# Four fused attention and feed-forward layers: block ends, gathers of the mixtures of experts, their return and the inversion of their slots

**Trace summary.** The page is one execution under the profiler, slowest core; times in us unless marked ns, Lnnn a source line. Parts: engine busy times, 40 slices in busy tenths (PEclk is TensorE's granted clock), DMA queues, the critical chain, the costliest instruction groups (busy, mean ns, idle before and its releaser), DMA issues. The chain is left out here.

```text
span 1636.3 us, 29488 instructions
## 1 busy us (share of the span) xinstructions
PE 1359.6 (83%) x9286; PEld 1069.0 (65%) x9287; DVE 1039.3 (64%) x2785; ACT 761.6 (47%) x1808; POOL 505.0 (31%) x538
## 2 busy tenths in 40 slices
PE   4977999999999999999998789369575598359992
PEld 3754777877787777887776548347352376349991
DVE  4455776767767777777764664479777698623223
ACT  1304565556655566555653234037386265123330
POOL 3232222222222222332321217336421245066320
PEclk9987999999999999999998699789885799669996
DMA  8000000000000000000003435350100000122104
GB/s 309 17 1 0 2 1 1 0 1 0 0 27 29 7 2 0 0 0 0 1 1 137 176 123 165 134 211 2 40 1 0 6 1 1 52 81 73 41 30 158
DMA packets 29276, 74.96 MB, mean 46 GB/s; under 512 B 7799, under 2 KB 13192, under 8 KB 27388
## 3 DMA queue, kind: packets, MB, share of 16 engines
q1 hardware_dynamic: 22364, 55.67, 9.2%
q0 software_dynamic: 6816, 18.14, 3.6%
HBM read 54.44 MB, written 20.88 MB: 46 GB/s over the span
## 5 line engine op out<-in xcount | busy, mean ns | idle before, releaser
L1082 PE MATMUL banks<-l_ffn_in_wqkv,l_ffn_hT 128*128 128x512 f32 x384 | 181.7, 610 | 0.8 <-ACT l_ffn_hT L1246 0.8
L1165 PE MATMUL banks<-l_ffn_h2T,l_ffn_in_w 128*128 128x128 f32 x1408 | 175.8, 277 | 0.0
L1165 PEld LDWEIGHTS banks<-l_ffn_h2T,l_ffn_in_w 128*128 128x128 f32 x1408 | 167.1, 192 | 7.5 <-issue 5.8
L1268 ACT ACTIVATE l_ffn_work<-l_ffn_work,l_ffn_att_bias 128x256 f32<-128x256 f32 x256 | 126.4, 495 | 71.7 <-DVE l_ffn_att_bias L1419 71.7
L1297 ACT ACTIVATE l_ffn_gate<-banks,l_ffn_layer_cols 128x128 f32<-128x128 f32 x160 | 51.9, 365 | 185.2 <-PE banks L1165 170.1
L1082 PEld LDWEIGHTS banks<-l_ffn_in_wqkv,l_ffn_hT 128*128 128x128 f32 x384 | 69.2, 193 | 75.7 <-issue 74.5
L1031 POOL TENSOR_TENSOR l_ffn_rden_wide<-l_ffn_att_rden,ones 128x512 f32<-128x512 f32 x32 | 33.3, 1041 | 255.0 <-DVE l_ffn_att_rden L1430 255.0
L1173 PE MATMUL banks<-l_ffn_in_w,l_ffn_ff 128*128 128x256 f32 (+1 forms) x384 | 104.5, 388 | 0.0
L2410 DVE COPY l_plan_c_all<-l_ffn_in_w 128x1024 f32 x39 | 30.8, 790 | 100.9 <-PE banks L2344 88.3
L2861 POOL TENSOR_TENSOR L__probs<-L__probs,L__rec 128x1024 f32<-128x1024 f32 x32 | 60.9, 1903 | 98.7 <-DVE L__rec L2821 98.7
L1305 ACT ACT_TABLE_LOAD x68 | 87.2, 1283 | 1.2
(11 more groups left out here) (438 smaller groups left out, 3365.2 us busy)
## 6 DMA issues: line engine op xcount, KB each, us to landing
l_plan_rows<-l_plan_pairs SPq DMA_DIRECT2D x16, 512.0 KB, 8.0
l_ffn_in_w<-in_L_w SPq DMA_DIRECT2D x2, 4096.0 KB, 17.6
l_ffn_in_down<-in_L_down SPq DMA_DIRECT2D x1, 4096.0 KB, 13.0
l_plan_pairs<-l_plan_rows SPq DMA_DIRECT2D x4, 1024.0 KB, 7.0
l_plan_table<-l_plan_rows SPq DMA_DIRECT2D x8, 512.0 KB, 2.8
l_ffn_in_wqkv<-in_L_wqkv SPq DMA_DIRECT2D x1, 3072.0 KB, 11.6
l_ffn_in_w<-in_L_w SPq DMA_DIRECT2D x4, 640.0 KB, 12.4
x_res<-in_x SPq DMA_DIRECT2D x4, 512.0 KB, 5.4
```

What stands on the lines that cost most here:

```text
L1082: mm = pe.matmul(ps[:, (Q, K, V)[n], :], hT[:, m.b, m.odd, ch, 1 - ch:P + 1 - ch], wqkv[:, bass.ds(m.layer, 1), ch, n * INNER:(n + 1) * IN ...
L1165: mm = pe.matmul(ps[:, HIDDEN[pair], to:to + P], w1[:, ch, at:at + P], h2T[:, ch, m.b, :], start=(j % 2, n, ch) == (0, 0, 0), stop=ch == D ...
L1268: ex = nc.scalar.activation(work[:, m.b, slot, :], work[:, m.b, slot, :], ACT.Exp, bias=bias[:, m.b, slot:slot + 1], scale=-1.0, accum_out ...
```

**Old kernel.**

| what | value |
|---|---|
| median of 3 runs | 1634.3 us (1633.06 to 1641.83) |
| profiled execution: its own time | 1638.14 us |
| profiled execution: span | 1636.3 us |
| PE busy | 1359.6 us, 83% |
| DVE busy | 1039.3 us, 64% |
| ACT busy | 761.6 us, 47% |
| POOL busy | 505.0 us, 31% |
| granted TensorE clock, mean | 0.914 |
| layer 1's mixture, from its first c_all (927.91) to its last rstd (1075.20) | 147.3 us |
| layer 3's mixture, from its first c_all (1394.09) to the end | 242.2 us |

**Task.**

```python
def moe_layer_1(x, w_router, w_gate, w_down):            # D = 256, hidden 512
    gates = softmax(x @ w_router.T)
    topk_gates, topk_idx = top_k(gates, 2)
    expert_mask = one_hot(topk_idx, 8).sum(axis=1)
    position_in_expert = cumsum(expert_mask, axis=0) - 1
    keep = take_along_axis(expert_mask * (position_in_expert < capacity), topk_idx) > 0
    topk_gates = topk_gates * keep / ((topk_gates * keep).sum() + 1e-6)
    hidden = silu(x @ w_gate.T)
    return sum(combine[:, e] * (hidden @ w_down[e].T) for e in range(8))
def moe_layer_3(x, gate_w, w1, w2):                      # D = 256, hidden 512
    gates, idx = top_k(x @ gate_w, 2); gates = softmax(gates)
    return sum(gates[:, c] * (silu(x @ w1[idx[:, c]]) @ w2[idx[:, c]]) for c in range(2))
```

**Change tried.**

1. Every block is made with `no_gpsimd_drain=True`: GpSimd does not drain at its end. Where a later block reads what GpSimd wrote last, its readers get a wait for GpSimd's semaphore.
2. `own_experts` issues three gathers ahead, then the gather of tile t+3 once row t is copied, and VectorE waits for each tile's gather alone. `shared_hidden_experts` gathers eight tiles ahead, not all 24.
3. `experts_return` of layer 1: ScalarE multiplies the first choice by its gate, GpSimd adds it to x, VectorE adds the second choice and takes the statistics; GpSimd adds eps and takes the power once for two turns.
4. `route`: the tile and row of a slot come from a rounding by the constant MAGIC in place of a comparison with all tile bounds, its difference and its sum; the 0/1 matrices hold two columns (partition, item) and not three; `in_row` is made in two halves, and the matmuls begin after the first.

```diff
-    with nc.Block() as block:
+    with nc.Block(no_gpsimd_drain=True) as block:
...
@@ route
-    place = sb("place", [P, ITEMS, 3, n_tiles], BF16)
+    place = sb("place", [P, ITEMS, 2, n_tiles], BF16)
...
-            p.wait_ge(s.in_tile_ready.sem, s.in_tile_ready.at(0))
-            p.tensor_tensor(place[:, :, 2, :], in_tile[:], const[:, of_choice].unsqueeze(2).broadcast_to((P, ITEMS, n_tiles)), ALU.mult)\
-             .then_inc(s.choice_placed.sem, 1)
...
-            pe.wait_ge(s.placed.sem, s.placed.at(0))
-            pe.wait_ge(s.choice_placed.sem, s.choice_placed.at(0))
             for i in range(ITEMS):
-                mm = pe.matmul(ps[PLACES][:, 0:3 * n_tiles], in_row[:, i, :], place[:, i, :, :].rearrange("p c n -> p (c n)"),
+                if i % (ITEMS // 2) == 0:
+                    pe.wait_ge(s.placed.sem, s.placed.at(0, i // (ITEMS // 2) + 1))
+                mm = pe.matmul(ps[PLACES][:, 0:2 * n_tiles], in_row[:, i, :], place[:, i, :, :].rearrange("p c n -> p (c n)"),
...
-            dve.link(v.tensor_tensor(above[:], slot[:].unsqueeze(2).broadcast_to((P, ITEMS, n_tiles + 1)),
-                                     const[:, of_p][:, 0:n_tiles + 1].unsqueeze(1).broadcast_to((P, ITEMS, n_tiles + 1)), ALU.is_gt))
-            v.tensor_tensor(in_tile[:], above[:, :, 0:n_tiles], above[:, :, 1:], ALU.subtract).then_inc(s.in_tile_ready.sem, 1)
-            dve.link(v.tensor_reduce(high[:], above[:], AX.X, ALU.add))
-            dve.link(v.tensor_scalar(high[:], high[:], -float(P), float(P - 1), ALU.mult, ALU.add))
-            dve.link(v.tensor_tensor(low[:], slot[:], high[:], ALU.add))
-            v.tensor_tensor(in_row[:], low[:].unsqueeze(2).broadcast_to((P, ITEMS, P)),
-                            const[:, to_p].unsqueeze(1).broadcast_to((P, ITEMS, P)), ALU.is_equal)
+            dve.link(v.tensor_scalar(high[:], slot[:], 1.0 / P, (P - 1) / 2.0 / P, ALU.mult, ALU.add))
+            dve.link(v.tensor_scalar(high[:], high[:], MAGIC, None, ALU.add))
+            dve.link(v.tensor_scalar(high[:], high[:], -MAGIC, float(P), ALU.add, ALU.mult))
+            v.scalar_tensor_tensor(low[:], high[:], -1.0, slot[:], ALU.mult, ALU.add)
+            dve.link(v.tensor_tensor(in_tile[:], high[:].unsqueeze(2).broadcast_to((P, ITEMS, n_tiles)),
+                                     const[:, of_p][:, 1:n_tiles + 1].unsqueeze(1).broadcast_to((P, ITEMS, n_tiles)), ALU.is_equal))
             v.tensor_scalar(place[:, :, 0, :], in_tile[:], p_col[:], None, ALU.mult)
-            v.tensor_tensor(place[:, :, 1, :], in_tile[:], const[:, of_item].unsqueeze(2).broadcast_to((P, ITEMS, n_tiles)), ALU.mult)\
-             .then_inc(s.placed.sem, 1)
+            v.tensor_tensor(place[:, :, 1, :], in_tile[:], const[:, of_item].unsqueeze(2).broadcast_to((P, ITEMS, n_tiles)), ALU.mult)
+            for half in range(2):
+                own = slice(half * ITEMS // 2, (half + 1) * ITEMS // 2)
+                v.tensor_tensor(in_row[:, own, :], low[:, own].unsqueeze(2).broadcast_to((P, ITEMS // 2, P)),
+                                const[:, to_p].unsqueeze(1).broadcast_to((P, ITEMS // 2, P)), ALU.is_equal).then_inc(s.placed.sem, 1)
...
-            dve.link(v.tensor_copy(flat(of_slot[:]), ps[PLACES][:, 0:3 * n_tiles]))
+            dve.link(v.tensor_copy(flat(of_slot[:]), ps[PLACES][:, 0:2 * n_tiles]))
+            dve.link(v.tensor_scalar(tile[:], of_slot[:, 1, :], 1.0 / CHOICES, -0.75, ALU.mult, ALU.add))
+            dve.link(v.tensor_scalar(tile[:], tile[:], MAGIC, None, ALU.add))
+            dve.link(v.tensor_scalar(tile[:], tile[:], -MAGIC, 0.0, ALU.add, ALU.max))
...
-HIDDEN_AHEAD = DROPPING_TILES
+HIDDEN_AHEAD = 8
...
@@ own_experts
+            def gather_behind(t):
+                turn, j = divmod(t, WIDTH)
+                if t + WIDTH < n_tiles:
+                    p.wait_ge(s.row_copied.sem, s.row_copied.at(turn, j + 1))
+                    gather(t + WIDTH)
...
             p.wait_ge(plan.table_kept, 16 * PAIRS)
-            for t in range(until[2]):
+            for t in range(WIDTH):
                 gather(t)
+            for t in range(2):
+                gather_behind(t)
             for t in range(n_tiles):
                 turn, j = divmod(t, WIDTH)
+                gather_behind(t + 2)
                 p.wait_ge(s.y_copied.sem, s.y_copied.at(turn, j + 1))
                 p.indirect_dma_start(pairs, bass.IndirectOffsetOnAxis(ap=to_pair[:, t:t + 1], axis=0), y[:, j, :], None,
                                      bounds_check=P * ITEMS - 1, oob_is_err=False).then_inc(scattered[j], 16)
                 if t:
                     landed(t - 1)
-                if until[2] + t < n_tiles:
-                    gather(until[2] + t)
             landed(n_tiles - 1)
...
             def copy_row(m):
                 v.wait_ge(s.rowT_psum.sem, s.rowT_psum.at(m.turn, m.k - WIDTH))
+                v.wait_ge(gathered[m.j], m.turn * 16 + 16)
...
-            pipeline(v, dve, turns, WIDTH, Slots, first, step, cuts, wait_rows)
+            v.wait_ge(plan.table_kept, 16 * PAIRS)
+            pipeline(v, dve, turns, WIDTH, Slots, first, step)
@@ experts_return, with statistics
+            def first_choice(t):
+                p.wait_ge(s.gate_ready.sem, s.gate_ready.at(t))
+                x = by_batch(e.x[:])[:, :, t, :]
+                p.tensor_tensor(x, of_choice(t, 0), x, ALU.add).then_inc(s.bias_added.sem, 1)
...
+                for t in range(TILES):
+                    if t + 1 < TILES:
+                        first_choice(t + 1)
+                    if t % 2:
+                        rstd(t // 2)
...
+                        gated = nc.scalar.activation(back[:, i, :], back[:, i, :], ACT.Copy, scale=plan.weights[:, i:i + 1])
+                    gated.then_inc(s.gate_ready.sem, 1)
...
-                for c in range(CHOICES):
+                if with_stats:
+                    v.wait_ge(s.bias_added.sem, s.bias_added.at(t))
+                for c in range(1 if with_stats else 0, CHOICES):
...
-                    dve.link(mv)
-                    v.tensor_tensor(e.mean_var[:, t::TILES, :], e.mean_var[:, t::TILES, :],
-                                    e.zero_eps[:].unsqueeze(1).broadcast_to((P, BATCH, 2)), ALU.add).then_inc(s.ln_var.sem, 1)
+                    mv.then_inc(s.ln_var.sem, 1)
```

More of the change, by code:

```diff
@@ L710, in first @@
                 def first(one, two, three):
+                    v.wait_ge(s.ln_rstd.sem, s.ln_rstd.base)
                     normal(one)
@@ L775, in _ @@
             def _(pe):
+                pe.wait_ge(s.cT_kept.sem, s.cT_kept.base)
                 turned_maximum_pe(e, pe, top[:], gtop_row[:], BATCH, 2)
@@ L940, in l0_ffn @@
         begin(8, s.pT_act, s.pT_dve)
+        prepared = s.ln_rstd.base
         begin(4, s.ln_var, s.ln_rstd)
@@ L1307, in first @@
                 def first(new):
+                    a.wait_ge(s.ln_rstd.sem, prepared)
                     copy_hT(new)
@@ L1492, in first @@
                 def first(new):
+                    v.wait_ge(s.ln_rstd.sem, prepared)
                     take_y(new)
@@ L1727, in expert_constants @@
 def expert_constants():
-    rows = [np.arange(MAX_TILES + 1) * P, np.arange(P), np.arange(ITEMS) // CHOICES, np.arange(EXPERTS) * CAPACITY_TILES * P,
-            np.arange(ITEMS) % CHOICES + 1]
+    rows = [np.arange(MAX_TILES + 1) * P, np.arange(P) - (P - 1), np.arange(ITEMS) + 1, np.arange(EXPERTS) * CAPACITY_TILES * P]
     at = np.cumsum([0] + [len(r) for r in rows])
@@ L1780, in route @@
     const, p_col, tri32 = given.const, given.p_col, given.tri32
-    _, (of_p, to_p, of_item, of_base, of_choice) = expert_constants()
+    _, (of_p, to_p, of_item, of_base) = expert_constants()
     c_all, weights, rows = plan.c_all, plan.weights, plan.rows
@@ L1807, in route @@
     slot = sb("slot", [P, ITEMS])
-    above = sb("above", [P, ITEMS, n_tiles + 1])
     in_tile = sb("in_tile", [P, ITEMS, n_tiles], BF16)
@@ L1811, in route @@
     low = sb("low", [P, ITEMS])
-    place = sb("place", [P, ITEMS, 3, n_tiles], BF16)
-    of_slot = sb("of_slot", [P, 3, n_tiles])
+    place = sb("place", [P, ITEMS, 2, n_tiles], BF16)
+    of_slot = sb("of_slot", [P, 2, n_tiles])
+    tile = sb("tile", [P, n_tiles])
     empty = sb("empty", [P, n_tiles])
@@ L1826, in route @@
     begin(PAIRS, s.cT_psum, s.cT_ready)
-    begin(1, s.ones_set, s.logits_psum, s.max_ready, s.probs_ready, s.routed, s.sums_psum, s.in_tile_ready, s.choice_placed, s.placed, s.prep_psum)
-    with nc.Block() as block:
+    begin(1, s.ones_set, s.logits_psum, s.max_ready, s.probs_ready, s.routed, s.sums_psum, s.prep_psum)
+    begin(2, s.placed)
+    with nc.Block(no_gpsimd_drain=True) as block:
         @block.sync
@@ L2018, in _ @@
             v.wait_ge(s.prep_psum.sem, s.prep_psum.at(0))
-            dve.link(v.tensor_copy(flat(of_slot[:]), ps[PLACES][:, 0:3 * n_tiles]))
[L2020 to L2023, removed]
```

(66 more changed lines are left out.)

**Effect.** Run time went down by 1.8%.

The kernel takes 1605.94 us (median of 8 runs, 1602.01 to 1610.72) against 1634.4 us before (8 runs). The ratio is 0.9819, with a 95% interval of 0.98 to 0.9838: 28.5 us less. The profiled execution of the changed kernel took 1605.13 us, its span is 1603.1 us.

The account below looks back on a forecast made before the run. In the two mixtures one engine's chain at a time (VectorE, GpSimd with its DMAs, TensorE) was taken to set the end. Terms 4.5 + 6 + 2.5 + 5.5 + 6.5 + 1 = 26 us; shaded to 1610 us, range 1600 to 1621.

Parts of the forecast that it names:

- The drain: From the last scatter to the return's first load: without GpSimd's drain, 3.5 us less in layer 3, 2 us in layer 1.
- the ends of all other blocks: Block ends other than those of the two experts' blocks: about 1 us less together.
- The begin of layer 3's experts: Start of layer 3's experts: VectorE begins after one gather in place of six, 5 x 1.26, about 6 us less.
- The interruption for the second group: Layer 3's experts: VectorE's 11.22 us wait for the second group goes, mostly hidden behind TensorE's queue; 2.5 us less.
- Layer 3's routing: Comparison and sum leave VectorE, about half the matmuls' 3.33 us moves under in_row's second half, columns shrink; 4.5 us less.
- Layer 1's routing: Routing in layer 1: no gain expected, since TensorE's hidden products end later there.
- Layer 1's return: Additions and eps move off VectorE: about 2.1 us a turn instead of 3.0, 6.5 us less after a longer start.
- The rival: Gathers behind the last scatter's landing delay each of 39 tiles 0.6 us: 23 us given back, about 1632 us; no separate chance.

**Why the prediction was right.**

The forecast was 1610 us, 1600 to 1621, faster. Measured were 1605.9 us, 28.5 us less than before.

**The main cause.** Two waits that hung on the mixtures' indirect DMAs. First, GpSimd's drain at the end of a block whose last work is indirect DMAs: with the drain put back alone the kernel took 1618.4 us, 12.4 us more, and the way from the last scatter to the return's first load went from 1.70 to 5.71 us in layer 1 and from 1.41 to 7.85 us in layer 3. Second, layer 3's group waits: with 24 gathers ahead and three group waits put back alone the kernel took 1621.6 us, 15.6 us more, with 8.6 us of it before the first up product. Between the two profiles the drain's two ways account for 10.9 us and the begin of layer 3's experts and its interruption for 11.7, of 33.2. The third part, layer 3's routing, shows in the timeline (5.4 us longer when put back alone); in the time it is not shown (1608.2 us against 1605.9).

**The drain, sized at 3.5 and 2 us: the mechanism was right, the size half.** It measured 6.9 and 4.0 us between the two profiles. The step that fell short took most of the 8.3 us between scatter and load for the landing, which has to be waited for in any case; landing and block change together are 1.4 to 1.7 us. I had 1 us more for the ends of all other blocks. With all drains back, three ends without indirect DMAs, where GpSimd works last, grew by 0.4 us each, so this estimate was about right.

**The begin of layer 3's experts, sized at 6 us: 9.1 us.** Five gathers at 1.26 us are 6.3 of them. The term missed that the group wait stood also ahead of two copies of weights that need no gather. They ran from 1450.06 to about 1451.8 before; now they run while the first gather is under way.

**The interruption for the second group, sized at 2.5 us: 2.6 us between the profiles.** That most of VectorE's 11.22 us was hidden behind TensorE's queue was right. It is no fixed price: with the group waits put back alone TensorE stood for 3.36 us in place of 1.42, came back at a granted clock of 0.54, and the interruption cost 6.2 us.

**Layer 3's routing, sized at 4.5 us: 6.1 us.** 5.4 of them lie between the slot sum and the copy of the inverted slots. The term left out a small operation on 32 columns that took 0.96 us beside GpSimd's multiplication; the new one takes 0.18 us. Another 1.1 us stands ahead of the changed operations, where the same code took from 26.7 to 27.9 us in the runs, and the way behind the copy grew by 0.4. Layer 1's routing gained nothing behind TensorE's hidden products, as said.

**Layer 1's return, sized at 6.5 us: nothing.** This is the step that failed. I forecast 2.1 us a turn in place of 3.0, set by GpSimd, after a start some 0.7 us longer. A turn in the middle of the stage takes 2.92 us, near the 2.98 of before, and the start is 2.1 us longer. What the eight turns and the end gained, 2.0 us, went into that start. With the return put back alone the kernel took 1603.7 us and the stage 28.7 us in place of 29.75. Two causes hold the turn. The order in GpSimd's queue makes a ring: its next additions stand behind a power that waits for VectorE. With the additions three turns ahead the stage took 26.93 us, 2.8 less. And VectorE's additions, which read two tensors in SBUF, take 1.8 to 1.9 us a pair beside a GpSimd addition in place of 0.85: with GpSimd's additions left out as well the stage took 21.29 us, 5.6 less, of which 4.0 are these pairs and 1.4 the start. The forecast moved half of VectorE's additions to GpSimd as if the two ran freely side by side. The Trainium skill says of this, in "SBUF — State Buffer", section "SBUF: two separate sides", that VectorE and GpSimd share a port pair under an exclusive lock, which a VectorE operation with two SBUF inputs wants against a GpSimd operation that reads SBUF, and the loser blocks for the whole instruction. The traces agree: of a long pair one addition takes 1.40 to 1.52 us in place of 0.45 to 0.48 and ends 0.28 us after GpSimd's, while VectorE's statistics, which read one tensor, take 0.41 us beside a GpSimd addition as without one.

**The rival**, a gather that comes late because it stands behind the landing of the last scatter and costs each of 39 tiles 0.6 us, did not come: the tile takes 3.73 us in both kernels. VectorE waits up to 3.1 us for a gather, but TensorE has a tile in its queue meanwhile.

The sum was 26 us and came to 28.5 (28.4 between the two profiles from layer 1's routing on): the drain and the begin of the experts gave 8.5 us more than I counted, the routing 1.6 more, the return 6.5 less. Luck has a part in how near the time came: three terms too small stood against one that did not come at all.

Open: why the drain costs 6.4 to 6.9 us in layer 3 and 4.0 in layer 1, and why the 5.4 us of the routing hardly show in the time. No run separates either.

**What to carry to other kernels.**

Look at the gap between the last indirect DMA of a block and the first instruction of the next: a drain of GpSimd there cost 4 to 7 us, where a semaphore on the landing had already been waited for. Put a wait in front of the one instruction that needs it, not at the head of a queue that also holds work that doesn't. When work goes from VectorE to GpSimd, price both at their rate beside each other (here a pair of additions of 0.85 us became 1.8), and keep what feeds the next turn ahead, in GpSimd's queue, of what waits for this one.

**What the runs showed of the hardware.**

A GpSimd drain behind indirect DMAs whose landing had been waited for still took 4.0 us after 24 gathers and 24 scatters and 6.4 us after 39 and 39; where GpSimd had only computed, three block ends were 0.4 us longer with it. After TensorE had stood for 3.36 us the granted clock of the next 5 us was 0.54, nearly the lower of its two levels (1.2 of 2.4 GHz), where after 1.42 us in the kernel before it kept 1.00. A VectorE addition of two SBUF tensors that met one of GpSimd's ended 0.28 us after it, 1.40 to 1.52 us in place of 0.45 to 0.48. Layer 0's feed-forward, the same code, took from 758.3 to 764.2 us in the profiled executions.
